# Waiting for the banks of a PSUM ring two chunks at a time in the routed heads

**Profiler page.** How to read it: one execution, slowest core, us unless ns; L and a number is a source line. 1 busy time by engine, 2 the same in 40 slices (tenths; PEclk the granted TensorE clock), 3 DMA queues, 4 the chain that set the end, 5 groups by cost and what they waited for, 6 DMA issues and landing times.

```text
span 3113.8 us, 46610 instructions
## 1 busy us (share of the span) xinstructions
PE 2902.8 (93%) x14178; PEld 2214.3 (71%) x14178; DVE 2460.6 (79%) x6985; ACT 1553.3 (50%) x3724; POOL 1473.3 (47%) x2111
## 2 busy tenths in 40 slices
PE   6889999898776799999999999999999999999996
PEld 3455555555433688888888888888888888888775
DVE  4666678768643689888888888888888888888886
ACT  2457776777553344444444444444444444444454
POOL 2223444344333155455555555555545555555555
PEclk8999999999877899999999999999999999999999
DMA  4222222221010301101110010111010010101111
GB/s 126 85 73 66 93 69 73 83 88 38 21 68 27 142 28 41 72 28 41 58 41 28 29 71 28 41 58 41 28 72 28 30 69 28 41 28 72 35 41 61
DMA packets 62281, 170.66 MB, mean 55 GB/s; under 512 B 12496, under 2 KB 26064, under 8 KB 51408
## 3 DMA queue, kind: packets, MB, share of 16 engines
q1 hardware_dynamic: 62032, 167.69, 15.7%
HBM read 131.73 MB, written 35.39 MB: 54 GB/s over the span
## 4 chain that ended last, share of the span: by engine, by line
PE 61%; DVE 4%; issue 1%; POOL 1%; ACT 0%; ACTq 0%; POOLq 0%; DVEq 0%
PE psB L1736 52%; PE psB L1819 6%; PE psB L1809 3%; DVE vacc L1599 1%; DVE pTB L1648 1%; DVE room L1599 0%; DVE vacc L1595 0%; DVE nmaxB L1642 0%; DVE rounds L1638 0%; DVE statsC L1705 0%; POOL total L1436 0%; DVE room L1595 0%; ACT late L1549 0%; DVE vsum L1634 0%; ACT pTB L1518 0%
## 5 line engine op out<-in xcount | busy, mean ns | idle before, releaser
L1736 PE MATMUL psB<-whl,rounds 128*128 128x512 f32 x6144 | 1446.1, 391 | 6.2 <-DVE vacc L1599 3.9
L1736 PEld LDWEIGHTS psB<-whl,rounds 128*128 128x128 f32 x6144 | 1148.5, 188 | 247.1 <-DVE vacc L1599 6.5
L1499 ACT ACTIVATE room<-psB,go 128x256 f32<-128x256 f32 x1024 | 422.0, 471 | 350.9 <-PE psB L1736 347.2
L1436 POOL TENSOR_TENSOR total<-room 128x256 f32<-128x256 f32 x256 | 189.2, 739 | 782.6 <-ACT room L1499 772.8
L1599 DVE SCALAR_TENSOR_TENSOR vacc<-psB,gs,vacc 128x128 f32<-128x128 f32 x1536 | 434.9, 342 | 30.3 <-PE psB L1736 28.6
L1436 POOL TENSOR_TENSOR total<-total,room 128x256 f32<-128x256 f32 x512 | 387.9, 758 | 87.2 <-ACT room L1499 30.0
L770 DVE CUSTOM_DVE_ANT_0 psA<-psA,cmask 128x128 f32<-128x128 f32 (+3 forms) x512 | 249.2, 498 | 191.8 <-PE psA L1003 188.8
L1509 ACT ACTIVATE rounds<-vsum 128x128 fp32r<-128x128 f32 x256 | 79.6, 311 | 449.9 <-DVE vsum L1634 449.9
L1003 PE MATMUL psA<-rounds 128*128 128x256 f32 (+2 forms) x512 | 221.3, 439 | 30.8 <-DVE nmx L770 16.4
L593 ACT ACTIVATE room<-psA 128x384 f32<-128x384 f32 (+1 forms) x384 | 196.8, 522 | 101.1 <-PE psA L1025 86.8
L1599 DVE SCALAR_TENSOR_TENSOR room<-psB,go,room 128x256 f32<-128x256 f32 x512 | 222.0, 474 | 27.8 <-PE psB L1736 27.8
(11 more groups left out here) (186 smaller groups left out, 4544.8 us busy)
## 6 DMA issues: line engine op xcount, KB each, us to landing
rounds<-routed_input SPq DMA_DIRECT2D x65, 1024.0 KB, 4.8
rounds<-split_heads SPq DMA_DIRECT2D x384, 64.0 KB, 2.3
room<-in_wf SPq DMA_DIRECT2D x8, 2304.0 KB, 10.1
split_heads<-raw SPq DMA_DIRECT2D x30, 512.0 KB, 2.8
routed_input<-xhl SPq DMA_DIRECT2D x8, 1024.0 KB, 4.1
x_in<-in_x SPq DMA_DIRECT2D x8, 512.0 KB, 4.2
x<-in_x SPq DMA_DIRECT2D x8, 512.0 KB, 4.9
routed_residual<-x SPq DMA_DIRECT2D x8, 512.0 KB, 2.6
```

The costliest lines, as they stand in the source:

```text
L1436: g.tensor_tensor(out=total[:], in0=weighted[:, 0, :] if k == 1 else total[:], in1=weighted[:, k, :], op=ALU.add).then_inc(added, 1)
L1499: a.activation(weighted[:, k, :], ps[:, RING + c % NRING, e * D:(e + 1) * D], ACT.Copy, scale=go[:, t, 2 * pair + e:2 * pair + e + 1]).the ...
L1736: last = mm(out, stationary(s), moving(m), start=(k == 0), stop=(k == n - 1))
```

**Timings so far.**

| what | value |
|---|---|
| median of 3 runs | 3115.82 us (3113.61 to 3116.97) |
| the profiled execution: its time | 3115.56 us |
| the profiled execution: its span | 3113.8 us |
| mean granted TensorE clock | 0.968 |
| TensorE matmuls (PE) | 2902.8 us busy, 93% |
| TensorE weight loads (PEld) | 2214.3 us busy, 71% |
| VectorE (DVE) | 2460.6 us busy, 79% |
| ScalarE (ACT) | 1553.3 us busy, 50% |
| GpSimd (POOL) | 1473.3 us busy, 47% |
| value and output chunks, q, k and scores (L1736), all on the chain that ended last | 52% of the span |

**Task.**

```python
q = einsum('bsd,hpd->bhsp', x, q_w)
k = einsum('bsd,hpd->bhsp', x, k_w)
xv = einsum('bsd,hedp->bshep', x, v_w)               # every expert's value
v = einsum('bshep,bshe->bhsp', xv, gate_v)           # weighed by the gates, top 2 of 8
att = softmax(einsum('bhqp,bhkp->bhqk', q, k) * SCALE)
ctx = einsum('bhqk,bhkp->bqhp', att, v)
weighted = ctx[:, :, :, None, :] * gate_o[..., None]
out = einsum('bshep,hepd->bsd', weighted, o_w)       # every expert's output, weighed
```

**Modification.** TensorE's wait on the ring is asked for once before each chunk, by `ring_free`. It now does nothing before an odd chunk, and before an even one waits for its own bank and for the next chunk's. A bank that held the first half of a value (`pair` 0) brings no wait, and one that held the second half waits for all eight weighings of the value; the two halves always fall on an even chunk and the odd one behind it.

```diff
+
             def ring_free(i, c, last=False):
-
+                if c % 2 == 0:
+                    bank_free(i, c, last)
+                    bank_free(i, c + 1, last)
+
+            def bank_free(i, c, last):
                 was, of = c - NRING, i
                 if was < 0:
                     if i == 0:
...
                 value, t, pair = (False, *divmod(was, OCH)) if last else chunk_of(of, was)
                 if value:
-                    pe.wait_ge(gated, gated_of(of) + value_gated(of, t, (pair + 1) * (E // VCH)))
+                    if pair:
+                        pe.wait_ge(gated, gated_of(of) + value_gated(of, t, E))
                 elif pair in SCALAR_PAIRS:
                     pe.wait_ge(scaled, scaled_of(of) + t * (E // 2) + 2 * SCALAR_PAIRS.index(pair) + 2)
```

**Forecast.** The prediction took TensorE's matmuls to bound the kernel where the change acts. Stalls of 0.2 and 0.58 us over 63 turns add 49 us, nothing is gained from dropped waits: 3165 us, between 3146 and 3182.

**Effect.** Run time went up by 1.5%.

| what | before | after |
|---|---|---|
| median | 3116.31 us (4 runs) | 3164.9 us (4 runs, 3161.63 to 3165.7) |
| ratio | | 1.0151, 95% interval 1.0136 to 1.0166 |
| the profiled execution's span | 3113.8 us | 3162.6 us |
| mean granted TensorE clock | 0.968 | 0.965 |
| PE busy | 2902.8 us | 2939.6 us |

What follows compares the result with a forecast made beforehand.

Steps and rivals of the forecast that it cites:

- TensorE sets the pace: In the loop, the chain of waits runs through TensorE's matmuls alone: 78 in 17.69 us, a turn of 31.80 us.
- Stall in outputs(0): Third output chunk after values(0): its weight load, due at 2027.62, must wait for VectorE's release at 2027.80; about 0.2 us.
- Stall in outputs(2): Third output chunk after values(3): load due at 2044.83, VectorE's last weighing ends at 2045.38; stall 0.5 to 0.6 us.
- The signal from VectorE: From VectorE's release of a bank to TensorE's waiting weight load: at most 0.07 us.
- The delay is not made good later: TensorE has no slack and VectorE's run hangs on TensorE's earlier chunks: (0.2 + 0.58) x 63 turns = 49 us.
- Nothing for the waits that go away: TensorE's ring waits: stretches with waits after every three or six matmuls still keep pace, so their removal gains nothing.
- the strongest other side: Four waits fewer in 64 turns, perhaps 0.03 us each, VectorE in time: about 3108 us; faster by over 0.2%: chance 0.03.

**Why the prediction was right.**

The main cause of the loss is that TensorE asks for the second half of a value, in the bank of an odd chunk, one chunk of three matmuls (0.68 us) earlier than it needs that bank, at two places where VectorE has not yet weighed it: the third chunk of outputs(0) and that of outputs(2). With the value banks alone waited for one at a time again, and the output banks still two at a time, the kernel took 3119.11 us against 3116.82 (ratio 1.0009, interval 0.9999 to 1.0018), while the change took 3164.9 us, 1.0151 times the time before. The prediction said 3165 us, between 3146 and 3182.

- **TensorE sets the pace, so that every stall counts.** Right, in all but the last six turns. In the middle of the loop the chain of waits held TensorE's matmuls alone before, 31.80 us a turn; after, it runs over VectorE's weighings and the turn is 32.56 us, 0.76 us longer.
- **Stall in outputs(0), said to be about 0.2 us.** Right. Before, the second half of values(0) was free at 2027.80 us and the third output chunk's first matmul began at about 2027.84, but the weight load comes 0.22 us ahead of its matmul, and it is the load that waits. After, the loads stood idle for 0.28 us there and the stretch of 78 matmuls grew from 17.69 to 17.90 us. With the waits on values(3) put back, which leaves this stall alone, the kernel was 10.8 us slower than before, 0.17 us a turn.
- **Stall in outputs(2), said to be 0.5 to 0.6 us.** Right. VectorE weighs values(3) late, behind a maximum and two low parts of the probabilities. The prediction's own terms add up to 0.62 us (free at 2045.38, 0.07 for the signal, the load due at 2044.83), and that is what the weight load lost: 0.66 us idle where the usual gap is 0.04. But the block of value and output matmuls grew by only 0.53 us, since the six loads behind the stall took 1.27 us up to the next stage, where six at the usual pace take 1.36. With the waits on values(0) put back, which leaves this stall alone, the kernel was 31.8 us slower than before, 0.50 us a turn, and a turn in the middle was 0.61 us longer.
- **The signal from VectorE takes at most 0.07 us.** Right: the weight load began 0.05 us after the last weighing ended, at both places.
- **The delay is not made good later, and returns in each of 63 turns.** Right for the 51 turns in the middle, which are 0.77 us longer each, 39.2 us in all: VectorE's work up to values(3) hangs on TensorE's earlier chunks, so that it shifts with them, and the turn stays near 32.6 us. Wrong for the last six, in which TensorE did have slack: VectorE takes a norm's statistics there and the context waits for it in both kernels, so that the turn grew only from 33.53 to 33.69 us. Those six turns gave 1.3 us and not 4.7. That the total of 49 us came out as closely as 48.6 is in part luck: of the 48.8 us between the two traces, 2.9 lie in the loop's first turn and 2.1 ahead of it, which the two stalls do not explain.
- **Nothing for the waits that go away.** Right in size, but the strongest other side, that four waits fewer a turn save perhaps 0.03 us each, went by the count of waits alone. The waits are four fewer, but eight chunks of a turn now carry two, and for these TensorE has 447 semaphore instructions more. Their cost does not show either: with the same 47057 instructions and the two stalls gone the kernel was 2.3 us slower than before, with an interval for the ratio from 0.9999 to 1.0018.

What no step of the prediction looked at is how close the other waits lie behind. With VectorE's fourth maximum moved behind values(3), to have the second half weighed sooner, the idle time ahead of the load in outputs(2) fell from 0.66 to 0.28 us, but the kernel took 3167.75 us, no less than the change as it was: the fourth softmax tile was late on ScalarE, and outputs(3), which now asks for ScalarE's bank together with VectorE's, waited for it. With the banks of outputs(2) asked for one at a time as well, the loss against the kernel before fell from 50.9 to 38.9 us (3157.96 us), and the context waited instead. How much of this the reordering would cost with all waits as before was not tried.

**What to carry to other kernels.**

A wait that is made coarser to save instructions should be checked for whether it saves any: here two waits at one matmul, on different engines' counts, took an instruction more each time, and the program grew by 447. Its price is set by the one release that it moves. For each place, set the end of the work that frees the second buffer against the start of the weight load of the earlier chunk, not against its matmul, and multiply what is missing by the turns in which TensorE still sets the pace. A ring of four banks asked for in pairs lets TensorE run less far ahead of its readers. Before releases are made earlier by reordering an engine's work, look at who gets the work that now comes later.

**What the runs showed of the hardware.**

- The busy time of PE hides a stall. In the stretch from 1500 to 2500 us PE was busy for 993 of 1000 us after, although each turn was 2.4% longer; the stall of 0.53 us in outputs(2) shows as 0.24 us of idle time on PE, since a matmul's record (mean 394 ns) reaches over the pitch of 227 ns. The idle time of the weight loads, 0.66 us with a usual gap of some 0.04 us in it, shows it better. With the early wait on values(3) taken out and the one on values(0) left, PE was busy for 1000.00 of the 1000 us, although the stall of 0.17 us a turn was there.
- The granted clock in that stretch stayed at full speed (1.00, the level of 2.4 GHz) in both kernels, though TensorE now paused twice a turn. The Trainium skill, "TensorE: Matmul & The Clock Gate", section "A second HAM failure mode: psum-queue depth-cycling", tells of a kernel whose clock swung when TensorE idled briefly between groups on cycling banks; pauses of 0.2 and 0.5 us in 32.6 us did not bring that about here.
- Waits doubled on one chunk, with about seven semaphore instructions more in a turn (median 51 ns each on TensorE's queue), left the pitch of TensorE's matmuls as it was: 78 in 17.72 us, against 17.69 us before.
- From the end of the weighing on VectorE that frees a bank to the start of the weight load that waited for it, 0.05 us passed, at both places (2021.92 to 2021.97 and 2039.69 to 2039.74).
